# A rare-case path of a count matrix moved behind its last tile, and one product moved between the last one-hots

### What does this kernel compute?

```python
h = relu(layernorm(x))
for layer in (0, 1):                       # SAGE
    mean = segment_sum(h[src], dst) / max(count(dst), 1)
    h = relu(mean @ Wl.T + bl + h @ Wr.T)
x = x + h
h = relu(layernorm(x))                     # message passing with a GRU and a batch norm
m = relu(concat([h[src], edge_attr]) @ W1.T + b1) @ W2.T + b2
agg = segment_sum(m, dst)
x = x + h + batchnorm(gru(agg, h))
```

### Which lines change?

The general way leaves tile 20 on VectorE and TensorE. On VectorE it comes after the last addition to `AT`; on TensorE it comes after the first `Wr0` product of `product_sv`, with its output in bank 2 instead of bank 0. The `Wr0` product of the second node tile moves behind count tile 161, and the four transposes of `Wr0` move four tiles ahead for it. Buffers of the general way trade places with others in memory, so the loads of the biases wait for the general way's end (`one_all`) instead of the last count tile's matmul.

```diff
@@ -62,7 +62,6 @@
 SOON = 24
 RI = 5
 RO = 6
-GENERAL_AT = 20
 
 GB = 5
 EB = 2
...
@@ -100,7 +99,8 @@
 H_TILES = range(H_AT, H_AT + 2 * NT, 2)
 RAW_TILES = [13, 16, 19, 21, 24, 26, 28, 32, 34, 38, 40, 44, 46] + [50 + 5 * c for c in range(20)]
 U_TILES = [48 + 11 * n + k for n in range(NT) for k in (0, 3, 6, 9)]
-WR0_TILES = range(151, 159, 2)
+WR0_TILES = range(147, 155, 2)
+WR0_PRODUCT = 161
 
 ADD_LAG = 2 * GA + 1
 LO_LAG = 5
...
@@ -225,8 +225,6 @@
         block_f = rows("block_f", [P, 2, P], f32)
         place_f = rows("place_f", [P, 2, P], f32)
         key_f = rows("key_f", [P, 2, P], f32)
-        away = rows("away", [P, 4, TC], f32)
-        keyW = rows("keyW", [P, TC], f32)
         reach = rows("reach", [P, 5, NA + 1], f32)
         narrow = rows("narrow", [P, 4], f32)
         line = rows("line", [1, 3, ET], f32)
...
@@ -276,11 +274,12 @@
         za = [tmps(f"za{j}", [P, D], f32) for j in range(2)]
         keyed = Part(za_at, 4 * KB)
         hots.append(Part(za_at, 4 * KB)("hots2", [P, TB * ROWS * 64], f16))
-        placeF = keyed("placeF", [P, TC], f32)
-        keyF = keyed("keyF", [P, TC], f32)
-        from_w = keyed("from_w", [P, NWA], f32)
+        places = keyed("places", [P, NB * TB], f16)
+        keysA = keyed("keysA", [P, NB * TB], f16)
+        keyW = keyed("keyW", [P, TC], f32)
         one_b = keyed("one_b", [P, P], f16)
         one_k = keyed("one_k", [P, NT * AW], f16)
+        away = Part(ht_at, 4 * KB)("away", [P, 4, TC], f32)
         cntb = Part(ht_at, 5 * KB)("cntb", [P, NP], f32)
         gates = Part(tmp_at, 12 * KB)
         td = [gates(f"td{j}", [P, D], f32) for j in range(2)]
...
@@ -292,8 +291,9 @@
         one_hots = Part(bias_at, 10 * KB)
         numbers = one_hots("numbers", [P, TB, ROWS * 64], f16)
         marks = one_hots("marks", [P, NB * TB, 2 * ROWS], f16)
-        places = one_hots("places", [P, NB * TB], f16)
-        keysA = one_hots("keysA", [P, NB * TB], f16)
+        placeF = one_hots("placeF", [P, TC], f32)
+        keyF = one_hots("keyF", [P, TC], f32)
+        from_w = one_hots("from_w", [P, NWA], f32)
         bl0_b = bias("bl0_b", [P, D], f32)
         bl1_b = bias("bl1_b", [P, D], f32)
         b1_b = bias("b1_b", [P, D], f32)
...
@@ -306,7 +306,7 @@
         ps = ctx.enter_context(nc.psum_tensor("ps", [P, 8 * D], f32))
         bank = [ps[:, b * D:(b + 1) * D] for b in range(8)]
         psT = [bank[6], bank[7]]
-        psO = bank[0][:, 0:NT * AW]
+        psO = bank[2][:, 0:NT * AW]
         psG = [bank[b][:, 0:NT * AW] for b in (2, 3, 4)]
         psQ = [ps[:, 2 * j * D:2 * (j + 1) * D] for j in range(QB)]
         psR, psE = bank[6], bank[7]
...
@@ -406,7 +406,7 @@
                 if m + RI < len(RAW) + KC:
                     load_raw(m + RI)
                 store_turned(m)
-            sp.wait_ge(S["hot_used"], FULL)
+            sp.wait_ge(S["one_all"], 1)
             for t, a in ((bl0_b, bl0), (bl1_b, bl1), (b1_b, b1), (G_b, run_var), (B_b, beta)):
                 sp.dma_start(t[:, :], a.partition_broadcast(P)).then_inc(S["bias_loaded"], 16)
             sp.dma_start(b2col[:, :], b2.rearrange("(k p) -> p k", p=P), allow_slow_non_contiguous=True)\
...
@@ -935,8 +935,6 @@
                     dve.wait_ge(S["a_added"], g)
                 else:
                     dve.wait_ge(S["at_zero"], NT)
-                if GA * g + ADD_LAG > GENERAL_AT:
-                    dve.wait_ge(S["one_all"], 1)
                 o = AT[:, :, bass.ds(base, AW)]
                 dve.tensor_tensor(o, psG[g % 3].rearrange("p (s d) -> p s d", s=NT), o, ALU.add)\
                    .then_inc(S["a_added"], 1)
...
@@ -959,7 +957,7 @@
 
             def general_way():
 
-                dve.wait_ge(S["a_added"], (GENERAL_AT - ADD_LAG) // GA + 1)
+                dve.wait_ge(S["a_added"], NA)
                 windows_a, tiles_a = general_rounds(dve)
                 off = dve.value_load(tab[0:1, 66:67], min_val=0, max_val=ET - 1)
                 base_a = dve.value_load(tab[0:1, 67:68], min_val=0, max_val=A_MAX)
...
@@ -1002,8 +1000,6 @@
                     add_counts((t - ADD_LAG) // GA)
                 if t == 10:
                     edge_tables()
-                if t == GENERAL_AT:
-                    general_way()
                 if t == 27:
                     dve.wait_ge(S["sums_made"], 2 * NT + 1)
                     dve.tensor_scalar(mv[:, :, 0], sums[:, 1, :], -1.0, None, ALU.mult)
...
@@ -1023,7 +1019,7 @@
                     u_lo_of(0, U_TILES.index(t - 8) // KC)
             for g in range((FULL - 1 - ADD_LAG) // GA + 1, NA):
                 add_counts(g)
-            dve.wait_ge(S["a_added"], NA)
+            general_way()
 
             exact = dve.value_load(tab[0:1, 80:81], min_val=0, max_val=1)
 
...
@@ -1426,6 +1420,10 @@
                 if t in U_TILES:
                     step_u(U_TILES.index(t) // KC, U_TILES.index(t) % KC)
 
+                if t == WR0_PRODUCT:
+                    pe.wait_ge(S["tr_lo"], JOB[("Wr0", KC - 1)] + 1)
+                    product(bank[5], nodes(hT, 1), weights("Wr0"))
+
             def product_u(layer, n):
 
                 i = layer * NT + n
...
@@ -1446,7 +1444,12 @@
                     pe.wait_ge(S["a_added"], NA - 1)
                 if i >= 2:
                     pe.wait_ge(S["z_made"], i - 1)
-                product(bank[4 + n % 2], nodes(hT, n), weights(f"Wr{layer}"))
+
+                if i == 0:
+                    product(bank[4], nodes(hT, 0), weights("Wr0"))
+                    general_way()
+                elif i > 1:
+                    product(bank[4 + n % 2], nodes(hT, n), weights(f"Wr{layer}"))
                 if n == 0:
                     pe.wait_ge(S["u_whole"], layer + 1)
                 o = bank[2 + n % 2]
```

### What does the profiler show before the change?

One profiled execution on the slowest core, in us unless ns is written; L12 is line 12 of the kernel. 1 busy time (PEld: TensorE's weight loads), 2 busy tenths in 40 slices (PEclk: granted clock), 3 DMA queues, 4 the chain that ended last, 5 costly groups with the idle time before them and its releaser, 6 DMA issues.

```text
span 776.1 us, 10247 instructions
## 1 busy us (share of the span) xinstructions
PE 725.5 (93%) x3461; PEld 580.6 (75%) x3461; DVE 557.9 (72%) x777; ACT 349.0 (45%) x661; POOL 225.6 (29%) x225
## 2 busy tenths in 40 slices
PE   4579989999999998978999999999999999999996
PEld 2357757888888886857777777777768888788785
DVE  5799994756425446659999999999985642233897
ACT  8684330211310003428888888888852512112110
POOL 1000000000000002447777776767410000345322
PEclk9999998999999999999999999999999999999999
DMA  7476734100021212858888888788803010110343
GB/s 235 132 233 208 216 125 123 55 2 1 3 92 34 90 39 96 298 186 250 261 254 267 258 245 256 237 249 251 284 9 102 8 54 1 55 54 28 122 149 106
DMA packets 76613, 109.99 MB, mean 142 GB/s; under 512 B 6580, under 2 KB 47272, under 8 KB 75534
## 3 DMA queue, kind: packets, MB, share of 16 engines
q1 hardware_dynamic: 57502, 55.13, 22.8%
q0 software_dynamic: 13360, 43.79, 18.4%
q10 hardware_dynamic: 5696, 10.37, 3.8%
HBM read 90.18 MB, written 19.08 MB: 141 GB/s over the span
## 4 chain that ended last, share of the span: by engine, by line
PE 69%; issue 9%; DVE 4%; DMA 1%; POOL 1%; ACT 0%; POOLq 0%; DVEq 0%
PE ps L1365 29%; PE ps L1506 5%; PE ps L1519 5%; PE ps L1520 5%; PE ps L1508 5%; PE ps L1507 5%; PE ps L1589 4%; PE ps L1460 3%; PE ps L1461 3%; PE ps L1495 2%; PE ps L1349 1%; PE ps L1528 1%; PE ps L1548 1%; DVE slotB_lo L874 1%; DMA stage<-in_L_gnn_W_ih 1%
## 5 line engine op out<-in xcount | busy, mean ns | idle before, releaser
L505 POOL DMA_INDIRECT gathered<-p_table,srcI x167 | 158.1, 947 | 65.4 <-issue 48.2
L1101 DVE TENSOR_TENSOR ps<-ps,gathered 128x1024 f32<-128x1024 f32 x84 | 102.0, 1214 | 4.0 <-DMA gathered<-p_table,srcI 3.9
L492 POOL TENSOR_TENSOR xt<-x,h 128x512 f32<-128x512 f32 x10 | 13.3, 1338 | 311.0 <-ACT h L657 311.0
L1109 DVE SCALAR_TENSOR_TENSOR m_lo<-ps,m_hi 128x1024 fp32r<-128x1024 f32 x84 | 100.8, 1200 | 0.0
L677 ACT ACTIVATE m_hi<-ps 128x1024 fp32r<-128x1024 f32 x84 | 85.5, 1018 | 9.8 <-DVE ps L1101 8.7
L1460 PE MATMUL ps<-u_hi,AT 128*128 128x512 f32 x200 | 78.0, 390 | 0.0
L1461 PE MATMUL ps<-u_lo,AT 128*128 128x512 f32 x200 | 77.8, 389 | 0.0
L1506 PE MATMUL ps<-W1b_hi,eaT_hi 128*128 128x512 f32 x167 | 73.3, 439 | 2.8 <-DVE m_lo L1109 2.8
L1519 PE MATMUL ps<-m_hi,hot 128*128 128x512 f32 x167 | 66.6, 399 | 0.8 <-DVE m_lo L1109 0.8
L1508 PE MATMUL ps<-W1b_hi,eaT_lo 128*128 128x512 f32 x167 | 66.3, 397 | 0.0
L1507 PE MATMUL ps<-W1b_lo,eaT_hi 128*128 128x512 f32 x167 | 66.3, 397 | 0.0
(11 more groups left out here) (260 smaller groups left out, 1582.1 us busy)
## 6 DMA issues: line engine op xcount, KB each, us to landing
ea<-in_edge_attr SPq DMA_DIRECT2D x41, 256.0 KB, 4.4
turned<-outgoing SPq DMA_DIRECT2D x33, 256.0 KB, 3.3
stage<-turned SPq DMA_DIRECT2D x7, 1024.0 KB, 5.0
raw<-in_L_gnn_W_hh SPq DMA_DIRECT2D x12, 256.0 KB, 3.3
gathered<-p_table,srcI POOLq DMA_INDIRECT x167, 4.2
xh_stash<-xt SPq DMA_DIRECT2D x10, 256.0 KB, 3.1
h_stash<-h ACTq DMA_DIRECT2D x10, 256.0 KB, 2.7
p_table<-va ACTq DMA_DIRECT2D x10, 256.0 KB, 2.5
```

The source lines that it names most:

```text
L505: pool.indirect_dma_start(out=gathered[b][:, j * D:(j + 1) * D], out_offset=None, in_=p_table[:, :], in_offset=bass.IndirectOffsetOnAxis(a ...
L1101: dve.tensor_tensor(psQ[n % QB][:, 0:k], psQ[n % QB][:, 0:k], gathered[n % GB][:, 0:k], ALU.add)\
L1109: dve.scalar_tensor_tensor(m_lo[n % MB][:, 0:w], psQ[n % QB][:, 0:w], 0.0, m_hi[n % MB][:, 0:w].bitcast(f32), ALU.max, ALU.subtract).then_ ...
```

### How long did it take before?

| | |
|---|---|
| median of 3 runs | 779.03 us (778.44 to 780.6) |
| profiled execution | 777.95 us, its span 776.1 us |
| TensorE busy | 725.5 us (93%) |
| VectorE busy | 557.9 us (72%) |
| ScalarE busy | 349.0 us (45%) |
| count tiles | about 20 to 117 us |
| sums of the first layer | 122.6 us on |

### Faster or slower?

Run time went up by 1.1%.

The changed kernel takes 788.16 us (786.19 to 789.05, 4 runs), where the kernel before took 779.12 in the same session: a ratio of 1.0108, 95% interval 1.0092 to 1.0125, 9.0 us more. The profiled execution took 788.35 us with a span of 786.5, against 776.1 before.

A forecast was written before the change was run, and what follows sets the result against it. The prediction took the late transfer of biases and Wl1 to set the end of the changed stretch, then TensorE again: 7 us wait + 2.6 lower clock - 2.5 won at tile 20 = +7, giving 785.8 us, range 781.5 to 788.5.

The forecast's parts named there:

- The load's delay: Behind the general way: biases and Wl1 begin at 124 instead of 116.04 us, weights usable at 136.3, 8 us later.
- 7 us of lateness: At the second tile's column sums: of the load's 8 us, 1 is slack and 7 a wait of TensorE.
- The step that missed: At tile 20: without the general way TensorE's 2.67 us idle goes; 2.5 us counted as won, not 5.
- The product in the gap: Near the end of the count tiles: the second node tile's product moves into a 2.25 us wait for one-hots.
- the 2.85 us that the product saves later: At the second node tile: TensorE saves 2.85 us of product, a gain alone, but hidden by the wait for weights.
- The clock: After TensorE's wait: its next 12 matmuls take 5.46 us instead of 2.85, 2.6 us more.
- The way to the other side: At the Wl1 load: transfers go faster, weights land in time, 3.5 us won, 775.5 us; chance of faster 0.13.

### Why was the prediction right, and where a step of it missed?

The forecast was slower, 785.8 us in a range of 781.5 to 788.5. Measured were 788.16, near the upper end. The direction and the main mechanism held. One term, a gain, did not reach the end, and a smaller step, the place that the moved product was given, did not fit.

**The main cause.** The general way (the rare-case path) moved behind the last tile of the count matrix, and the bias loads, which reuse memory that it reads, wait for its end; the second layer's weights Wl1 are loaded behind them on the same queue. Part of that memory are the `numbers` of its one-hots, which lie there in the kernel before too; so it is not the trade of buffers alone that makes the loads wait. The first bias load went from 116.04 to 125.44 us. ScalarE and VectorE work in order and split Wl1 ahead of the first layer's sums, so the column sums of the second node tile end at 142.20 us where they ended at 133.97, and TensorE, which never waited there, stands 4.18 us and then runs its next product in 4.58 us instead of 2.76. With Wl1 alone loaded ahead of that wait, and the general way left where the change put it, the kernel took 782.9 us: 5.3 of the 9.0 us. At the end of the third node tile's product with Wr0 the profiled execution was 7.1 us ahead of the changed kernel's, of 10.0, 1.2 of them for another reason (a shorter stop ahead of the load). So the load is over half of the loss by either measure. No run moved the general way alone, without the product.

**The load's delay.** The forecast took its start as 8 us later, from the general way's own length, and 12.3 us from there to usable weights. The length was right: from the last addition's end at 119.61 to the end of the general way's addition at 125.36 are 5.75 us, where 4.2 + 1.2 and a small remainder were reckoned. From the first bias load to the first split were 11.3 us, 1.0 less than reckoned. That was luck: the loads began 1.4 us later than the 124 us reckoned, and the split came at 136.71, where 136.3 was forecast. At the column sums the forecast amounts to 7 us of lateness less 2.5 won; measured were 7.4 (142.20 against 134.82). The Trainium skill, page "DMA: Bandwidth & Descriptors", section "Issuing engines are not separate DMA queues", says that transfers started by different engines run on the same 16 DMA engines and interleave. No run here tried another engine: the kernel that won back 5.3 us issued the load earlier, from the same one, ahead of the wait.

**The step that missed: 2.5 us won at tile 20 and kept.** They were won. ScalarE's copy of the last transposed weight block starts at 102.61 us, where it stood at 105.33: 2.7 us earlier. The forecast then held that they would reach the end. Most of them were lost at tile 147. The transposes of Wr0 had moved four tiles ahead, and their split writes the memory from which the last transposed weights are still being stored; ScalarE waited 3.51 us for that store, TensorE stood 2.40 and 0.66 us, and over 110 to 115 us the granted clock was 0.66. By the last addition to the count matrix the kernel was 1.6 us behind instead of 2.5 ahead, so the loads began 9.4 us late, not 5.5. With these transposes alone back at their old tiles the last addition started at 115.79 us instead of 119.12: 3.3 of the 4.3 us lost on the way are theirs. This wait was in the diff, in two changed numbers and an unchanged line that waits for six stores, and the forecast read those four tiles only as what let the product be moved. With Wl1 early and these transposes back at their old tiles, the kernel took 780.3 us instead of 782.9: 2.6 us, clear of noise. With Wl1 late the same edit brought 1.2 us, from 788.2 to 786.9, which is hardly clear of it.

**The product in the gap.** The forecast put the second node tile's product into a wait of 2.25 us for one-hots and charged nothing for it. It does not quite fit: the product takes 2.75 us, the last one-hots are ready at 116.21 us, and TensorE comes to them at 117.58, 1.4 us later. With the transposes back at their old tiles the one-hots were ready at 113.01 and used at 114.52, and the lead at the last addition had shrunk from 2.6 to 1.8 us. But the 2.85 us that the product saves later were rightly held to be worthless behind a late load. Moved alone with its transposes, without the general way, the product made the kernel slower, 784.4 us against 779.3: the loads began 3.5 us later, and before the change the column sums had been ready only 0.85 us (134.82 - 133.97) ahead of TensorE. Both halves of the change spend that slack, one by delaying the load and one by bringing TensorE to it sooner.

**The clock.** The forecast charged 2.6 us for 12 matmuls at the lower clock after the wait. Measured were 1.8 (4.58 - 2.76), and 0.5 more for the transposes ahead of them (0.96 for 0.49). After stops of 5.24 and 4.91 us in two other kernels the same product took 4.01 and 4.12 us; with no stop, and after one of 1.26 us, it took 2.77. Over 143 to 148 us the granted clock is 0.54, close to the lower level of 1.2 GHz; in the kernel before it was 1.00 throughout this stretch:

```profile
143.00:148.00 5.00, 5.00 (x16) 4.04 (x15) 4.90 (x8) 1.63 (x3) 0.00 (x0) 0.54 0.01 3
```

The matmuls there start 0.43 us apart. The Trainium skill, page "TensorE: Matmul & The Clock Gate", section "Wait — 56ns, not 53.3ns?", has 426.7 ns for 512 columns at the lower clock, and the trace agrees; for the higher clock it has 215.7 ns, while this kernel's matmuls stand 228 ns apart, and the measurement decides.

**The way to the other side.** The forecast held against itself that the weights might land in time and 775.5 us come out. With the weights in time they were 782.9, and with the transposes back as well 780.3. So the forecast of that branch was too good by about 5 us: even then VectorE waits for the last bias, which the same queue brings late, TensorE stands 1.26 us for the column sums, and the gaps of 2.4 and 2.2 us around the general way with the slow matmuls behind them take back what tile 20 and the product gave. That last balance is argued from rows; no run took the general way's gaps out alone.

### What carries over to other kernels?

When work is moved, look for every wait that counts its end, on the DMA queue above all: here memory shared with the biases made five bias loads, and one megabyte of weights behind them, wait for a path with a single matmul, and issuing the weights ahead of that wait gave back 5.3 of 9.0 us. Before an engine is relieved, find how long its next supplier is ready ahead of it; with 0.85 us of slack at the column sums, a product of 2.85 us taken from TensorE's path was lost to a longer wait. A step shifted by a few tiles can run into the transfer that frees its buffer: four tiles cost 2.6 us here, with the weights early. And where two edits differ by a microsecond or two, compare a place just behind them as well as the whole time, as a stretch of lower clock elsewhere can be as large.

### What did the runs show of the hardware that was not expected?

- Stops of nearly the same shape cost differently. In the changed kernel TensorE stood 2.40 and 0.66 us around the transposes of Wr0, and the granted clock from 110 to 115 us was 0.66. In the kernel with Wl1 loaded early, the same place had stops of 1.75 and 0.67 us, and the clock there stayed 1.00; its last addition started 1.2 us sooner (117.89 against 119.12), of which 0.65 are the shorter stop. Late in the kernel, a stop of 1.94 us for a weight load was followed by the lower clock (0.66 over 670 to 675 us), and in the changed kernel one of 1.68 us at the same place, at 674 to 676 us, was not.
- The transfer of Wl1, one megabyte behind the same six loads, took 9.4, 8.4, 9.4 and 9.4 us from issue in four profiles; with no bias load ahead of it, in the kernel with Wl1 loaded early, it took 4.8. The changed kernel has the one short time, with one profile of each kernel, so whether a difference of a microsecond there is chance is not shown.
- Between the last addition and the first of the general way's operations VectorE shows 2.69 us without work, 2.15 at the old place. The chain of the kernel with Wl1 early puts this time on its sequencer, in pieces of 0.30 and 0.18 us at the four lines that load loop bounds and offsets from memory:

```profile
118.42 0.31 DVEq L342
...
119.04 0.30 DVEq L343
...
119.65 0.30 DVEq L963
...
120.26 0.30 DVEq L964
```

The changed kernel's chain has the same pieces from 119.65 to 122.24. So about half of the general way's 5.75 us is the reading of numbers, and not its arithmetic. In the code they are ready from the start of the count tiles on; that reading them there would save the time is argued, not run.
